# Recommender tower on one core: the dense matmul as stacked fp32r parts, and the last 32 samples with a turned second layer

## The chip, the cores and the metric

The kernel runs on one core of one Trainium2 chip. The metric is device time in microseconds (us), the median of several runs. The profile is one further execution, with its own time and its own span from the first to the last instruction.

## The reference

512 samples, 39 embedding fields of 16 numbers each, looked up in 39 tables. Three compressed interaction layers follow, then a tower of three dense layers, all in fp32:

```
for i, S in enumerate([128, 128, 128]):
    Fk = h.shape[1]
    Wr = Ws[i].reshape(F0, Fk, S)
    out = relu(einsum('bfd,bgd,fgs->bsd', x, h, Wr) + bs[i][None, :, None])
    if i != n_layers - 1:
        h, direct = (out[:, :S // 2], out[:, S // 2:])
    else:
        direct = out
    outs.append(direct)
z = sum(concatenate(outs, axis=1), axis=-1)        # 64 + 64 + 128 = 256 per sample
h = concatenate([z, dense_ctx], axis=1)            # 256 + 16 = 272
h = maximum(h @ W_top1 + b_top1, 0.0)              # 272 -> 512
h = maximum(h @ W_top2 + b_top2, 0.0)              # 512 -> 256
y = h @ W_top3                                     # 256 -> 1
```

## The kernel before, in words

The batch is cut into 16 chunks (`CHUNKS`) of 32 samples (`ROWS`); 32 samples by 16 numbers make the 512 columns (`COLS`) of every tile. For each chunk GpSimd gathers the table rows, SyncE writes them to a scratch in DRAM and reads them back in shifted copies, `x_tiles`. VectorE multiplies pairs of tiles into `z` (`product`, L445, a ring of 8 slots), and TensorE multiplies `z` with the weights into one PSUM bank per layer, `acc[0]` to `acc[2]` (`group`, L657). A group in mode F is done in fp32, which the profile shows as two MATMUL records and two weight loads for each matmul. A group in mode G is done in fp32r: ScalarE writes the high part `z_hi` (`high`, L531), GpSimd the rest `z_lo` (`low`, L403), and TensorE runs three matmuls with high and low parts of the weights, one record each.

All five engines run programs written out by hand, with semaphores between them. What is done in which order is the order of the code of each engine; the loop over chunks is rolled, and the first and last chunks (`PROLOGUE`, `FINAL`) are written apart. Relus and bias of a layer are ScalarE's (`finish0`, `finish1`, `finish2`); VectorE then sums over the 16 numbers of a sample into `pooled01` and `pooled2` (L479, L485).

The tower runs in two parts (`TOWER_PARTS`, L129): part 0 has 480 samples and stands in the last chunk, between its layer 1 and its layer 2; part 1 has the last 32 samples and stands behind everything (`tower`, L682). In both the samples are the columns. The first layer has four blocks of 128 outputs. Each block adds three matmuls: `pooled01` (L695), the 16 dense rows `dense_sb` (L696), `pooled2` (L699). In part 1 the first two of all blocks run ahead, and the third waits for the last sum. ScalarE applies bias and relu (L588). The second layer has two blocks of four matmuls (L719) and ScalarE's relu (L592), the last layer two matmuls with one output row (L724) into `y_acc`. VectorE copies the 512 results (L527), and SyncE writes them out as one row (L384). The parts of part 1 end to end:

```
nc.tensor.matmul(a, wt1_sb[:, 0, at], pooled01[:, b0:b1], start=True, stop=False)
nc.tensor.matmul(a, wt1_dense[:, at], dense_sb[:, b0:b1], start=False, stop=False)
...
dve.wait_ge(y_acc_ready, len(TOWER_PARTS))
nc.vector.tensor_copy(y_sb[:, :], y_acc).then_inc(y_ready, 1)
```

At the start ScalarE's queue issues the loads of all weights (L616 to L633), then ScalarE splits the weights into high parts (L639, L644) and VectorE makes the low ones (L509, L515). ScalarE next places `x_same` (L552), and VectorE makes its first product (L472), once SyncE's loads of the first chunk have landed.

Of the kernel before, what the change touches and what calls it, by code (L numbers as in the profile page):

```python
# [92 lines left out]

class Chunk:
# [80 lines left out]
def build(nc, table, ids, bases, dense, w0, w0_mirror, w1, w2, b0, b1, b2, wt1, bt1, wt2, bt2, wt3, out):  # L175
# [11 lines left out]
    with ctx:  # L187
# [35 lines left out]
        dense_sb = sb("dense_sb", [DIM, BATCH])  # L223
        wt1_sb = sb("wt1_sb", [128, 2, 512])
        wt1_dense = sb("wt1_dense", [DIM, 512])
        wt2_sb = sb("wt2_sb", [128, 4, 256])
        wt3_sb = sb("wt3_sb", [128, 2])
        bt1_sb = sb("bt1_sb", [128, 4])
# [3 lines left out]
        top2 = x_tiles[:, 4:6, :]  # L232
        y_sb = sb("y_sb", [1, BATCH])

# [7 lines left out]
        h2 = ps("h2")  # L242

# [17 lines left out]
        top_loaded = sem("top_loaded")  # L261
        w0_summed = sem("w0_summed")
# [35 lines left out]
        def _(sp):  # L298
# [83 lines left out]
            iteration(Chunk(CHUNKS - 2), False)  # L382
            sp.wait_ge(y_ready, 1)
            sp.dma_start(out.rearrange("b a -> a b"), y_sb[:, :]).then_inc(out_written, 16)  # L384
            sp.wait_ge(out_written, 16)
# [58 lines left out]
        def _(dve):  # L444
# [55 lines left out]
            nc.vector.memset(mirror[:, :, :], 0.0).then_inc(mirror_cleared, 1)  # L500

# [23 lines left out]
            pool2(CHUNKS - 1)  # L525
            dve.wait_ge(y_acc_ready, len(TOWER_PARTS))
            nc.vector.tensor_copy(y_sb[:, :], y_acc).then_inc(y_ready, 1)  # L527

        @block.scalar
        def _(act):  # L530
# [46 lines left out]
            def finish2(c, run=None):  # L577
                act.wait_ge(z_used, made(c, len(GROUPS) - 1, run))

                nc.scalar.activation(direct2[:, :], acc[2][:, :], ACT.Relu, bias=bias[2][:, :])\  # L580
                    .then_inc(direct2_ready, 1)

            def tower_relus(part):
# [6 lines left out]
                for m in range(2):  # L590
                    act.wait_ge(top2_acc_ready, 2 * part + m + 1)
                    nc.scalar.activation(top2[:, m, b0:b1], top_acc(part, m)[:, b0:b1], ACT.Relu,  # L592
                                         bias=bt2_sb[:, m:m + 1]).then_inc(top2_ready, 1)

            def iteration(i, run=None, first=False):
                for g in range(len(GROUPS)):
# [7 lines left out]
                    if g == (END1 if run == FINAL else AFTER1):  # L604
                        finish1(i)
                        if run == FINAL:
                            act.wait_ge(top_loaded, 16 * 7)
# [20 lines left out]
            act.dma_start(wt1_dense[:, :], wt1[256:, :]).then_inc(top_loaded, 16)  # L628
# [4 lines left out]
            act.dma_start(dense_sb[:, :], dense).then_inc(top_loaded, 16)  # L633
# [23 lines left out]
        def _(pe):  # L657
# [24 lines left out]
            def tower(part):  # L682

                b0, b1 = TOWER_PARTS[part]
                pe.wait_ge(top_loaded, 16 * 7)

                pe.wait_ge(pooled01_ready, b1 // ROWS)
                if part:

                    pe.wait_ge(top2_ready, 2 * part)  # L690

                def without_layer2(m):
# [3 lines left out]
                    nc.tensor.matmul(a, wt1_dense[:, at], dense_sb[:, b0:b1], start=False, stop=False)  # L696
# [5 lines left out]
                if part:  # L702
# [13 lines left out]
                pe.wait_ge(top1_ready, 4 * part + 4)  # L716
# [5 lines left out]
                for m in range(2):  # L722
                    pe.wait_ge(top2_ready, 2 * part + m + 1)
# [81 lines left out]
```

## Time and profile before

| | us |
|---|---|
| median of 3 runs | 675.09 |
| lowest and highest | 674.06, 675.12 |
| profiled execution | 672.91 |
| its span | 671.1 |
| TensorE matmul busy | 627.0 (93%) |
| GpSimd busy | 493.3 (74%) |
| VectorE busy | 461.0 (69%) |
| TensorE weight loads busy | 348.5 (52%) |
| ScalarE busy | 244.1 (36%) |

The profile calls the engines PE (TensorE), PEld (its weight loads), DVE (VectorE), ACT (ScalarE), POOL (GpSimd) and SP (SyncE); a q behind a name is the engine's queue of instructions or DMAs. Matmuls are pipelined and the length of a record is modelled, so the distance from start to start is the better measure of what one costs. Bracketed behind a row is how long the engine was idle before it, and what ended that.

### The profile page before, as it was taken

To read this page: it belongs to the slowest core of one execution; us is meant where nothing else is said; L and a number is where in the kernel's file an instruction comes from. 1 tells how busy PE (TensorE), PEld (TensorE's weight loads), DVE (VectorE), ACT (ScalarE), POOL (GpSimd) and SP (SyncE) were. 2 spreads that over 40 slices of the span, in tenths; PEclk is the share of its full clock that TensorE was granted. 3 is DMA by queue.
4 is the path that set the end of the run, shared out by engine and by line. 5 is a ranking of instruction groups with operands and counts; after the bars stand their busy time and mean duration, and the time that the engine had idled before them with its cause. 6 is when DMAs were issued, how large, how long until landed. Compare 5 with 4: busy or idle time off the path is not lost.

```text
span 671.1 us, 7079 instructions
## 1 busy us (share of the span) xinstructions
PE 627.0 (93%) x1848; PEld 348.5 (52%) x1848; DVE 461.0 (69%) x432; ACT 244.1 (36%) x298; POOL 493.3 (74%) x324
## 2 busy tenths in 40 slices
PE   0078999999999999999999999999999999999998
PEld 0025464656555564646555565646465555656346
DVE  2255786959595976869594968778595949686510
ACT  1121432515251524426152515334261525252231
POOL 6434897969788887879697888888796979557042
PEclk9988999999999999999999999999999999999998
DMA  7674553626364555536264646446262646450000
GB/s 256 174 222 140 191 163 121 193 79 194 121 209 142 195 156 179 168 87 210 83 207 125 209 142 195 156 167 180 91 201 75 202 142 210 139 188 0 0 1 0
DMA packets 76807, 99.18 MB, mean 148 GB/s; under 512 B 28117, under 2 KB 31317, under 8 KB 76544
## 3 DMA queue, kind: packets, MB, share of 16 engines
q1 hardware_dynamic: 69378, 93.30, 42.7%
q10 hardware_dynamic: 2302, 4.52, 2.0%
q0 software_dynamic: 5120, 1.29, 1.9%
q8 instruction: 2, 0.03, 0.0%
q14 instruction: 5, 0.04, 0.0%
HBM read 97.80 MB, written 5.47 MB: 154 GB/s over the span
## 4 chain that ended last, share of the span: by engine, by line
PE 88%; issue 6%; POOL 5%; POOLq 0%; ACT 0%; DVE 0%
PE acc L677 84%; POOL gathered_x L399 4%; PE top_acc L719 1%; POOL z_lo L408 1%; PE top_acc L696 1%; PE top_acc L699 1%; PE top_acc L695 1%; POOLq L394 0%; PE acc L724 0%; ACT x_tiles L588 0%; DVE y_sb L527 0%; PE x_same L695 0%; PE acc L695 0%; PE acc L696 0%; PE x_same L696 0%
## 5 line engine op out<-in xcount | busy, mean ns | idle before, releaser
L677 PE MATMUL acc<-z,w_raw 128*128 128x512 f32 (+1 forms) x928 | 423.9, 597 | 35.4 <-DVE z L472 35.4
L472 DVE TENSOR_TENSOR z<-x_tiles,h 128x1024 f32<-128x1024 f32 x320 | 369.5, 1218 | 122.1 <-ACT h L555 99.8
L408 POOL TENSOR_TENSOR z_lo<-z,z_hi 128x1024 fp32r<-128x1024 f32 x144 | 339.1, 2389 | 87.3 <-ACT z_hi L541 87.2
L677 PEld LDWEIGHTS acc<-z,w_raw 128*128 128x128 f32 (+1 forms) x928 | 177.4, 191 | 210.6 <-issue 191.8
L541 ACT ACTIVATE z_hi<-z 128x1024 fp32r<-128x1024 f32 x144 | 152.2, 1058 | 141.9 <-DVE z L472 138.9
L399 POOL DMA_INDIRECT gathered_x<-table_dram,rows_now x160 | 151.3, 946 | 69.1 <-issue 69.1
L677 PE MATMUL acc<-z_hi,w_lo 128*128 128x512 f32 x288 | 164.9, 572 | 5.1 <-POOL z_lo L408 5.1
L677 PE MATMUL acc<-z_lo,w_hi 128*128 128x512 f32 x288 | 115.3, 401 | 0.0
L555 ACT ACTIVATE h<-acc,bias 64x512 f32<-64x512 f32 x64 | 41.4, 647 | 196.2 <-PE acc L677 195.3
L472 DVE TENSOR_TENSOR z<-x_tiles,x_same 117x1024 f32<-117x1024 f32 x64 | 67.1, 1085 | 55.8 <-DMA x_tiles<-x_scratch 39.1
L677 PE MATMUL acc<-z_hi,w_hi 128*128 128x512 f32 x256 | 102.1, 399 | 0.0
L677 PEld LDWEIGHTS acc<-z_hi,w_lo 128*128 128x128 f32 x288 | 54.8, 190 | 45.7 <-issue 28.0
L677 PEld LDWEIGHTS acc<-z_hi,w_hi 128*128 128x128 f32 x256 | 48.9, 191 | 36.1 <-issue 29.9
L677 PEld LDWEIGHTS acc<-z_lo,w_hi 128*128 128x128 f32 x288 | 54.6, 190 | 13.0
L552 ACT ACTIVATE x_same<-x_same_in 117x512 f32<-117x512 f32 x16 | 9.6, 602 | 44.1 <-DMA x_same_in<-x_scratch 44.1
L555 ACT ACTIVATE direct<-acc,bias 64x512 f32<-64x512 f32 x32 | 21.8, 682 | 0.8
L485 DVE TENSOR_REDUCE pooled<-direct 128x512 f32 (+1 forms) x16 | 10.9, 679 | 11.4 <-ACT direct L580 11.4
L580 ACT ACTIVATE direct<-acc,bias 128x512 f32<-128x512 f32 x16 | 11.0, 688 | 9.9 <-PE acc L677 9.5
L479 DVE TENSOR_REDUCE pooled<-direct 128x512 f32 (+1 forms) x16 | 10.9, 680 | 0.0
L719 PE MATMUL top_acc<-x_tiles,wt_sb 128*128 128x480 f32 (+1 forms) x32 | 9.3, 449 | 1.1 <-ACT x_tiles L588 1.1
L391 POOL TENSOR_TENSOR rows_now<-ids_sb,bases_sb 128x10 int32<-128x10 int32 x16 | 3.4, 214 | 7.9 <-DMA x_scratch<-gathered_x 5.4
L719 PEld LDWEIGHTS top_acc<-x_tiles,wt_sb 128*128 128x128 f32 x32 | 5.4, 216 | 5.0 <-issue 3.0
(38 smaller groups left out, 44.9 us busy)
## 6 DMA issues: line engine op xcount, KB each, us to landing
x_tiles<-x_scratch SPq DMA_DIRECT2D x64, 512.0 KB, 5.1
x_tiles<-x_scratch SPq DMA_DIRECT2D x32, 1024.0 KB, 5.3
x_tiles<-x_scratch SPq DMA_DIRECT2D x16, 768.0 KB, 7.8
x_tiles<-x_scratch SPq DMA_DIRECT2D x32, 128.0 KB, 6.8
x_scratch<-x_scratch SPq DMA_DIRECT2D x16, 234.0 KB
x_same_in<-x_scratch SPq DMA_DIRECT2D x48, 78.0 KB
gathered_x<-table_dram,rows_now POOLq DMA_INDIRECT x160, 2.3
w_raw<-w_dram ACTq DMA_DIRECT2D x2, 1280.0 KB, 7.7
```

The source lines that it names most:

```text
L399: nc.gpsimd.indirect_dma_start(gathered_x[0:n, g, :], None, table, bass.IndirectOffsetOnAxis(ap=rows_now[0:n, g:g + 1], axis=0)).then_inc( ...
L408: nc.gpsimd.tensor_tensor(z_lo[0:k, q, 0:n, :], z[0:k, s, 0:n, :], z_hi[0:k, q, 0:n, :].bitcast(F32), ALU.subtract)\
L472: nc.vector.tensor_tensor(z[0:k, s, 0:n, :], in0, h.unsqueeze(1).broadcast_to([k, n, COLS]), ALU.mult).then_inc(z_ready, 1)
L479: nc.vector.tensor_reduce(pooled01[:, bass.ds(i * ROWS, ROWS)], direct01[:, :].rearrange("p (r d) -> p r d", d=DIM), AX.X, ALU.add).then_i ...
L485: nc.vector.tensor_reduce(pooled2[:, bass.ds(i * ROWS, ROWS)], direct2[:, :].rearrange("p (r d) -> p r d", d=DIM), AX.X, ALU.add).then_inc ...
L541: nc.scalar.activation(z_hi[0:k, q, 0:n, :], z[0:k, s, 0:n, :], ACT.Copy)\
L552: nc.scalar.activation(x_same[0:PAIR_ROWS, :], x_same_in[:, :], ACT.Copy).then_inc(x_same_ready, 1)
L555: nc.scalar.activation(dst, acc[layer][p0:p0 + HALF, :], ACT.Relu, bias=bias[layer][p0:p0 + HALF, :]).then_inc(done, 1)
L580: nc.scalar.activation(direct2[:, :], acc[2][:, :], ACT.Relu, bias=bias[2][:, :])\
L677: final = nc.tensor.matmul(acc[layer][:, :], w, of, start=(first and t == j and u == 0), stop=(last and t == j + n - 1 and u == len(parts) ...
L695: nc.tensor.matmul(a, wt1_sb[:, 0, at], pooled01[:, b0:b1], start=True, stop=False)
L719: last = nc.tensor.matmul(top_acc(part, m)[:, b0:b1], wt2_sb[:, t, 128 * m:128 * (m + 1)], top1[:, t, b0:b1], start=(t == 0), stop=(t == 3))
```

## The change

The dense input of the tower's first layer, 16 rows, becomes 80 rows: high part, low part and high part again at rows 0, 32 and 64, with zeros between. Its weights are stacked as high, high and low. One fp32r matmul of 80 rows then gives the three products, where one fp32 matmul of 16 rows stood. The stacks are made at the start: VectorE clears two places in ring slot 0 of `z`, ScalarE's queue loads dense and weights three times each, ScalarE writes the high parts (two activations over 80 rows), and VectorE makes the low parts at two places of 16 rows.

For the last 32 samples the second layer is turned round: the relus of the first layer are the stationary operand (128 rows by 32 samples), `wt2_sb` is the moving one with 256 columns, so samples are partitions of the result `last_acc`. A matmul of one row of ones adds the bias. The relu, the product with the last layer's weights and the row sum are one VectorE instruction with `accum_out`. The results of the 480 samples are written first, those of the 32 by a DMA of their own. The last relu of layer 2 and its sum are done in two halves of 256 columns.

```diff
+DENSE_AT, DENSE_ROWS = (0, 32, 64), 64 + DIM
+TOP_LOADS = 7
...
+        dense_raw, wt1_raw = z[0:DENSE_ROWS, 0, 0, :], z[0:DENSE_ROWS, 0, 1, :]
...
+        last_acc = acc[2][0:ROWS, 0:256]
...
             sp.wait_ge(y_ready, 1)
-            sp.dma_start(out.rearrange("b a -> a b"), y_sb[:, :]).then_inc(out_written, 16)
-            sp.wait_ge(out_written, 16)
+            sp.dma_start(out[0:b0, :].rearrange("b a -> a b"), y_sb[:, 0:b0]).then_inc(out_written, 16)
+            sp.wait_ge(y_ready, 2)
+            sp.dma_start(out[b0:b1, :], y_last[:, :]).then_inc(out_written, 16)
+            sp.wait_ge(out_written, 32)
...
             nc.vector.memset(mirror[:, :, :], 0.0).then_inc(mirror_cleared, 1)
+            nc.vector.memset(dense_raw, 0.0).then_inc(dense_cleared, 1)
+            nc.vector.memset(wt1_raw, 0.0).then_inc(dense_cleared, 1)
+            nc.vector.memset(ones[:, :], 1.0).then_inc(ones_ready, 1)
...
+            dve.wait_ge(dense_high, 2)
+            for parts, raw, at in ((dense_parts, dense_raw, DENSE_AT[1]), (wt1_parts, wt1_raw, DENSE_AT[2])):
+                low_rows = slice(at, at + DIM)
+                nc.vector.tensor_tensor(parts[low_rows, :], raw[low_rows, :], parts[low_rows, :].bitcast(F32),
+                                        ALU.subtract).then_inc(dense_ready, 1)
+            dve.wait_ge(dense_ready, 2)
...
-            pool2(CHUNKS - 1)
-            dve.wait_ge(y_acc_ready, len(TOWER_PARTS))
+
+            for half in range(2):
+                dve.wait_ge(direct2_ready, CHUNKS + half)
+                nc.vector.tensor_reduce(
+                    pooled2[:, BATCH - ROWS + half * ROWS // 2:BATCH - ROWS + (half + 1) * ROWS // 2],
+                    direct2[:, half * COLS // 2:(half + 1) * COLS // 2].rearrange("p (r d) -> p r d", d=DIM),
+                    AX.X, ALU.add).then_inc(pooled2_ready, 1)
+            dve.wait_ge(y_acc_ready, 1)
             nc.vector.tensor_copy(y_sb[:, :], y_acc).then_inc(y_ready, 1)
+            dve.wait_ge(top_loaded, 16 * TOP_LOADS)
+            dve.wait_ge(y_acc_ready, 2)
+            nc.vector.scalar_tensor_tensor(weighted, last_acc, 0.0, wt3_all[:, :], ALU.max, ALU.mult,
+                                           accum_out=y_last[:, :]).then_inc(y_ready, 1)
...
+                if run == FINAL:
+                    for half in (slice(0, COLS // 2), slice(COLS // 2, COLS)):
+                        nc.scalar.activation(direct2[:, half], acc[2][:, half], ACT.Relu, bias=bias[2][:, :])\
+                            .then_inc(direct2_ready, 1)
+                    return
...
-            act.dma_start(dense_sb[:, :], dense).then_inc(top_loaded, 16)
+            act.dma_start(wt3_all[:, :], wt3_row.broadcast_to([ROWS, 256])).then_inc(top_loaded, 16)
+            act.dma_start(bt2_sb_row[:, :], bt2_row).then_inc(top_loaded, 16)
+            act.wait_ge(dense_cleared, 2)
+            for at in DENSE_AT:
+                act.dma_start(dense_raw[at:at + DIM, :], dense).then_inc(dense_loaded, 16)
+                act.dma_start(wt1_raw[at:at + DIM, :], wt1[256:, :]).then_inc(dense_loaded, 16)
...
+            act.wait_ge(dense_loaded, 16 * 6)
+            for parts, raw in ((dense_parts, dense_raw), (wt1_parts, wt1_raw)):
+                nc.scalar.activation(parts[:, :], raw, ACT.Copy).then_inc(dense_high, 1)
             place_same(0)
...
-                    nc.tensor.matmul(a, wt1_dense[:, at], dense_sb[:, b0:b1], start=False, stop=False)
+                    nc.tensor.matmul(a, wt1_parts[:, at], dense_parts[:, b0:b1], start=False, stop=False)
...
-                    pe.wait_ge(pooled2_ready, b1 // ROWS)
+                    pe.wait_ge(pooled2_ready, CHUNKS + 1)
                     for m in range(4):
                         add_layer2(m)
+
+                    nc.tensor.matmul(last_acc, ones[:, :], bt2_sb_row[:, :], start=True, stop=False)
+                    for t in range(4):
+                        pe.wait_ge(top1_ready, 4 + t + 1)
+                        last = nc.tensor.matmul(last_acc, top1[:, t, b0:b1], wt2_sb[:, t, :],
+                                                start=False, stop=(t == 3))
+                    last.then_inc(y_acc_ready, 1)
+                    return
```

The end of TensorE's program in the kernel before (each row is a MATMUL, output<-inputs and its shape):

```order
L695 MATMUL x_same<-pooled,wt_sb 128x32
L696 MATMUL x_same<-dense_sb,wt_dense 128x32
L699 MATMUL top_acc<-pooled,wt_sb 128x32 x2
L699 MATMUL acc<-pooled,wt_sb 128x32
L699 MATMUL x_same<-pooled,wt_sb 128x32
L719 MATMUL top_acc<-x_tiles,wt_sb 128x32 x8
L724 MATMUL acc<-x_tiles,wt_sb 1x32 x2
```

and after the change, where L764 is the bias and L767 the turned second layer:

```order
L749 MATMUL x_same<-pooled,wt_sb 128x32
L750 MATMUL x_same<-dense_parts,wt_parts 128x32
L753 MATMUL top_acc<-pooled,wt_sb 128x32 x2
L753 MATMUL acc<-pooled,wt_sb 128x32
L753 MATMUL x_same<-pooled,wt_sb 128x32
L764 MATMUL acc<-bt_sb_row,ones 32x256
L767 MATMUL acc<-wt_sb,x_tiles 32x256 x4
```

Ten matmuls of 32 columns became five of 256, and the last layer's are gone.

The start of ScalarE's program after the change, from the load of the second layer's bias to the placing of `x_same` (L593); `z` is ring slot 0, used for the raw dense rows and weights:

```order
L677 DMA bt_sb<-bt_dram 128x2
L678 DMA wt_all<-wt_row_dram 32x256
L679 DMA bt_sb_row<-bt_row_dram 1x256
L682 DMA z<-dense_dram 16x512
L683 DMA z<-wt_dram 16x512
...
L694 ACTIVATE w_lo<-w_raw 64x128
L698 ACTIVATE dense_parts<-z 80x512
L698 ACTIVATE wt_parts<-z 80x512
L593 ACTIVATE x_same<-x_same_in 117x512
```

Eight DMA issues stand ahead of the splits where the load of `dense_sb` stood, and two activations stand between the splits and `x_same`.

## Rows read from the trace of the kernel before

**Rows 1.** The page, part 4: the chain that ended last, shares of the span
```profile
PE 88%; issue 6%; POOL 5%; POOLq 0%; ACT 0%; DVE 0%
```

**Rows 2.** Timeline, tensor engine in the tower's first part; start, length, instruction, idle before
```profile
631.18 0.97 PE L695 MATMUL top_acc<-pooled,wt_sb 128*128 128x480 f32 x2
...
632.08 0.29 PEld L696 LDWEIGHTS top_acc<-dense_sb,wt_dense 16*128 16x128 f32 x2 [0.70 <-issue]
...
633.99 0.97 PE L695 MATMUL top_acc<-pooled,wt_sb 128*128 128x480 f32 x2
...
637.71 3.49 PE L719 MATMUL top_acc<-x_tiles,wt_sb 128*128 128x480 f32 x8 [0.75 <-ACT x_tiles L588]
...
638.21 0.19 PEld L719 LDWEIGHTS top_acc<-x_tiles,wt_sb 128*128 128x128 f32 x1 [0.21 <-issue]
...
639.82 0.19 PEld L719 LDWEIGHTS top_acc<-x_tiles,wt_sb 128*128 128x128 f32 x1 [0.21 <-issue]
```

**Rows 3.** Timeline, fp32r matmuls of layer 2 of the last chunk
```profile
659.17 0.40 PE L677 MATMUL acc<-z_hi,w_hi 128*128 128x512 f32 x1
...
661.27 0.39 PE L677 MATMUL acc<-z_lo,w_hi 128*128 128x512 f32 x1
```

**Rows 4.** Timeline, VectorE beside the tower's first part
```profile
636.26 0.68 DVE L479 TENSOR_REDUCE pooled<-direct 128x32 f32<-128x512 f32 x1
```

**Rows 5.** Timeline, from the last group's end to the output
```profile
661.50 0.30 PE L695 MATMUL top_acc<-pooled,wt_sb 128*128 128x32 f32 x2
...
661.70 0.69 ACT L580 ACTIVATE direct<-acc,bias 128x512 f32<-128x512 f32 x1 [9.53 <-PE acc L677]
...
662.42 0.69 DVE L485 TENSOR_REDUCE pooled<-direct 128x32 f32<-128x512 f32 x1 [11.40 <-ACT direct L580]
...
664.08 0.63 PE L699 MATMUL top_acc<-pooled,wt_sb 128*128 128x32 f32 x4
...
664.55 0.39 PE L699 MATMUL acc<-pooled,wt_sb 128*128 128x32 f32 x2
...
665.20 0.29 ACT L588 ACTIVATE x_tiles<-x_same,bt_sb 128x32 f32<-128x32 f32 x1
...
665.54 2.61 PE L719 MATMUL top_acc<-x_tiles,wt_sb 128*128 128x32 f32 x16 [0.38 <-ACT x_tiles L588]
...
668.82 0.68 DVE L527 COPY y_sb<-acc 1x512 f32<-1x512 f32 x1 [5.72 <-PE acc L724]
...
669.53 0.26 SPq L384 DMA_DIRECT2D out_dram<-y_sb  x1
```

**Rows 6.** Windows near the end: stretch, length, busy of five engines, clock, DMA, GB/s
```profile
666.00:667.00 1.00, 1.00 (x10) 1.00 (x9) 0.00 (x0) 0.29 (x1) 0.00 (x0) 0.84 0.00 0
667.00:668.00 1.00, 1.00 (x6) 1.00 (x5) 0.00 (x0) 0.00 (x0) 0.00 (x0) 0.50 0.00 0
```

**Rows 7.** DMA issues: out<-in, queue, count, size, us to landing
```profile
w_raw<-w_dram ACTq DMA_DIRECT2D x2, 1280.0 KB, 7.7
...
x_scratch<-gathered_x SPq DMA_DIRECT2D x16, 6.0 KB, 4.8
...
dense_sb<-dense_dram ACTq DMA_DIRECT2D x1, 32.0 KB, 6.9
...
bases_sb<-bases_dram SPq DMA_DIRECT2D x1, 5.0 KB, 1.7
...
wt_sb<-wt_dram ACTq DMA_DIRECT2D x1, 1.0 KB, 10.2
```

**Rows 8.** Timeline, the start: ScalarE's issues and the first products
```profile
10.23 2.56 ACTq L632 DMA_DIRECT2D bt_sb<-bt_dram  x1
...
12.81 0.62 ACTq L633 DMA_DIRECT2D dense_sb<-dense_dram  x1
...
28.36 0.60 ACT L552 ACTIVATE x_same<-x_same_in 117x512 f32<-117x512 f32 x1 [9.69 <-DMA x_same_in<-x_scratch]
...
31.40 2.47 DVE L472 TENSOR_TENSOR z<-x_tiles,x_same 117x1024 f32<-117x1024 f32 x2 [12.10 <-DMA x_tiles<-x_scratch]
```

More of the change, by code:

```diff
@@ L172, with build @@
 assert len(GROUPS) % RING == 0
-def build(nc, table, ids, bases, dense, w0, w0_mirror, w1, w2, b0, b1, b2, wt1, bt1, wt2, bt2, wt3, out):
+def build(nc, table, ids, bases, dense, w0, w0_mirror, w1, w2, b0, b1, b2, wt1, bt1, wt2, bt2, bt2_row, wt3, wt3_row, out):
     ctx = ExitStack()
@@ L222, in build @@
         pooled2 = sb("pooled2", [128, BATCH])
-        dense_sb = sb("dense_sb", [DIM, BATCH])
+        dense_parts = sb("dense_parts", [DENSE_ROWS, BATCH], F32R)
+        wt1_parts = sb("wt1_parts", [DENSE_ROWS, 512], F32R)
+        dense_raw, wt1_raw = z[0:DENSE_ROWS, 0, 0, :], z[0:DENSE_ROWS, 0, 1, :]
         wt1_sb = sb("wt1_sb", [128, 2, 512])
-        wt1_dense = sb("wt1_dense", [DIM, 512])
         wt2_sb = sb("wt2_sb", [128, 4, 256])
         wt3_sb = sb("wt3_sb", [128, 2])
+        wt3_all = sb("wt3_all", [ROWS, 256])
+        bt2_sb_row = sb("bt2_sb_row", [1, 256])
+        ones = sb("ones", [1, ROWS])
         bt1_sb = sb("bt1_sb", [128, 4])
@@ L232, in build @@
         top2 = x_tiles[:, 4:6, :]
+        weighted = x_tiles[0:ROWS, 6, 0:256]
         y_sb = sb("y_sb", [1, BATCH])
+        y_last = sb("y_last", [ROWS, 1])
         acc = {0: ps("acc0"), 1: ps("acc1"), 2: ps("acc2")}
@@ L261, in build @@
         top_loaded = sem("top_loaded")
+        dense_cleared = sem("dense_cleared")
+        dense_loaded = sem("dense_loaded")
+        dense_high = sem("dense_high")
+        dense_ready = sem("dense_ready")
+        ones_ready = sem("ones_ready")
         w0_summed = sem("w0_summed")
@@ L589, in tower_relus @@
                                          bias=bt1_sb[:, m:m + 1]).then_inc(top1_ready, 1)
-                for m in range(2):
-                    act.wait_ge(top2_acc_ready, 2 * part + m + 1)
+                for m in range(0 if part else 2):
+                    act.wait_ge(top2_acc_ready, m + 1)
                     nc.scalar.activation(top2[:, m, b0:b1], top_acc(part, m)[:, b0:b1], ACT.Relu,
@@ L606, in iteration @@
                         if run == FINAL:
-                            act.wait_ge(top_loaded, 16 * 7)
+                            act.wait_ge(top_loaded, 16 * TOP_LOADS)
                             tower_relus(0)
@@ L684, in tower @@
                 b0, b1 = TOWER_PARTS[part]
-                pe.wait_ge(top_loaded, 16 * 7)
+                pe.wait_ge(top_loaded, 16 * TOP_LOADS)
                 pe.wait_ge(pooled01_ready, b1 // ROWS)
                 if part:
-                    pe.wait_ge(top2_ready, 2 * part)
+                    pe.wait_ge(top2_ready, 2)
+                    pe.wait_ge(ones_ready, 1)
                 def without_layer2(m):
@@ L715, in tower @@
                         add_layer2(m)
-                pe.wait_ge(top1_ready, 4 * part + 4)
+                pe.wait_ge(top1_ready, 4)
                 for m in range(2):
@@ L722, in tower @@
                 for m in range(2):
-                    pe.wait_ge(top2_ready, 2 * part + m + 1)
+                    pe.wait_ge(top2_ready, m + 1)
                     last = nc.tensor.matmul(y_acc[:, b0:b1], wt3_sb[:, m:m + 1], top2[:, m, b0:b1],
@@ L793 @@
         "bt2": a["b_top2"].reshape(2, 128).T, "wt3": a["W_top3"].reshape(2, 128).T,
+        "bt2_row": a["b_top2"].reshape(1, 256), "wt3_row": a["W_top3"].reshape(1, 256),
     }
```

2 lines of the change are left out of this document (1 added, 1 removed).

## The prediction

> **What bounds the kernel now.** I read the chain that ended last first: 88% of the span is TensorE [rows 1]. So work taken from TensorE shortens the kernel one for one, wherever nothing else then arrives late. The change touches TensorE in two stretches only, so I read the timeline there. In the tower's first part (480 samples) the engine runs without a stop: four equal quarters, each of three fp32 matmuls [rows 2]. From the end of the last group, at 661.50, the rest is one serial tail: ScalarE, VectorE, TensorE's first layer, ScalarE, TensorE's second layer, ScalarE, the last layer, VectorE, the output [rows 5]. The clock windows of that tail [rows 6], the DMA landings [rows 7] and the start [rows 8] are there to bound what the change adds. The sum is made against the profiled execution, 672.91 us with a span of 671.1; it lies 2.2 us below the median of the runs, 675.09.
>
> **Part 0 of the tower: minus 3.9 us.** A quarter starts at 631.18 and the next at 633.99, so it takes 2.81 us [rows 2]. A matmul of 480 columns in fp32 is read from the second layer: its loads, two to a matmul, start at 638.21 and, four later, at 639.82, so 1.61 / 4 = 0.403 for each half and 0.806 for the matmul [rows 2]. Three of them are 2.42; the other 0.39 is what the quarter loses around the 16-row dense matmul. The row for its loads shows it: TensorE's loader had been idle 0.70 before it, while between loads of 128 rows it is idle 0.21, the next load running beside the matmul before [rows 2]. So two changes between 16 and 128 rows cost some 0.2 each. The change makes the dense matmul one fp32r matmul of 80 rows. In the last groups nine steps of fp32r matmuls with 512 columns lie between 659.17 and 661.27, so 0.233 each [rows 3], and 480 columns take 0.218. If the 80-row load is covered as the 128-row ones are, a quarter is 2 x 0.806 + 0.218 = 1.83, a saving of 0.98; four give 3.9. If it stays uncovered like the 16-row one, a quarter is 2.22 and four give 2.35. I take the first: 80 rows are over half the array, and the nearest rows in kind are those of 128. The page "TensorE: Matmul & The Clock Gate" of the Trainium skill (section The mechanism) says that a weight load overlaps matmuls in flight only when its row group differs; the loads of 128 rows beside matmuls of 128 rows speak against it here, and by it the 80-row load would gain no cover, which is the first rival below.
>
> Nothing else gets late through this. VectorE has filled its eight slots and summed by 636.26 + 0.68 = 636.94 [rows 4], and the second layer of part 0, which starts at 637.71 [rows 2], has over 6 us more to go, so groups that start 3.9 us earlier find their products. The relus between are not late either: each has one quarter in hand, 1.83, against 0.69 for a relu of 512 columns [rows 5].
>
> **Part 1, first layer: minus 0.9.** Before, eight matmuls of 32 columns start at 661.50 and the four that need the last pooled sum at 664.08: 0.645 for a pair [rows 5]. A 32-column matmul of 128 rows takes (664.55 - 664.08) / 2 = 0.235 where its neighbours go to other banks, and 2.61 / 8 = 0.33 in the second layer [rows 5]. The fp32r one is one half of such a matmul, 0.12 to 0.16. Four pairs are then 1.4 to 2.0, so TensorE is ready at 662.9 to 663.5. The pooled sum must be there too: ScalarE takes 0.69 for 512 columns and 0.29 for 32 [rows 5], 0.83 ns a column, so half a tile is 0.48 and both are done at 661.70 + 0.96 = 662.66. Half of VectorE's 0.69 is between 0.34 and 0.69; I take 0.42, which ends at 663.1. The halving thus gains next to nothing over the 663.11 of before: it pays the fixed part twice. Both paths meet at 663.2, a saving of 0.9, between 0.6 and 1.0.
>
> **Part 1, second and last layer: minus 1.45.** Before, from 664.08 to the copy's start at 668.82, 4.74 us [rows 5]. Now: four matmuls at 0.235 are 0.94; then the bias matmul and four of 256 columns, each 0.806 x 256 / 480 = 0.43, are 2.15; then 0.2 until VectorE starts. That is 3.3. The relus hide: the last one ends at 665.20 + 0.29, which is 1.41 after 664.08 [rows 5], and the matmul that needs it is due 2.66 after. The bias matmul runs while the first relu does. It gains 1.45 at the full clock. If the clock stands at 1.2 GHz for these five, they cost 2.15 more and the stretch is 0.7 longer than before.
>
> **VectorE's last step: minus 0.2.** The copy took 0.68 for 512 columns [rows 5]; 256 columns with a multiply and a sum lie between half of that and all of it. I take 0.45. The early copy of 480 samples has TensorE's second layer to hide under.
>
> **Output: plus 0.1.** Now 32 rows of 4 bytes go last, not one row of 2 KB. From the issue at 669.53 to the span's end, 671.1, are 1.57 [rows 5]. In quiet queues 5 KB in 40-byte rows landed in 1.7, the near bound; 64-byte rows written to DRAM under load took 4.8, the far one [rows 7]. I take plus 0.1, from 0 to plus 3.2. [...]
>
> **Start: 0.** ScalarE issued DMAs until 12.81 + 0.62 = 13.43, then worked 5.24 us until its idle time of 9.69 before 28.36 [rows 8]. The change takes two issues out and adds eight; at 0.6 each they end at 17.0, the splits at 22.3. The last dense load lands 6.9 after its issue [rows 7], at 23.9; two activations like the 0.60 one end at 25.1, 3.3 before ScalarE is needed. VectorE adds two subtractions of 512 columns, at most 0.69 each, and is done at 26.5, 4.9 before its first product at 31.40, ahead of which it sat idle 12.1 [rows 8]. Its three new memsets stand ahead of a wait that is already long. The queues carry 161 KB more in this time; 1280 KB took 7.7 us [rows 7], so it can push the scratch writes by at most 1.0. If the cover of ScalarE or VectorE goes, every microsecond later than these is one on the path.
>
> **Sum:** 3.9 + 0.9 + 1.45 + 0.2 - 0.1 = 6.35 less, 666.6 for the profiled execution; against the median, 675.09 - 6.35 = **668.7 us**.
>
> **Rivals.**
> - The 80-row load stays uncovered (0.20). For it: the same gap of 0.70 each time the rows change. Against: 80 rows fill more than half the array. It takes 3.9 - 2.35 = 1.55 back, and up to 0.3 in part 1: 670.4.
> - The clock falls inside the tail (0.15). The window from 666 to 667 has 0.84 and the next 0.50 [rows 6], so TensorE fell from 2.4 to 1.2 GHz at 666.7, 5.2 us after the last full matmul. The new tail ends its matmuls 1.7 + 3.1 = 4.8 us after that one, just inside. If it falls earlier by a hop, the 256-column matmuls pay for it where 32-column ones paid little: up to 2.15, so 670.9.
> - The start eats the gain (0.03), the side on which the kernel gets slower. One issue in the old list took 2.56, not 0.6, as its queue was full [rows 8]. If all six dense loads are issued at that pace, they end at 13.4 + 6 x 2.56 = 28.7; landing 10.2 later, as the load issued while the queue was full did [rows 7], they are there at 38.9. Two activations and the placing of x_same, 0.6 each, follow, and the first product starts at 40.7, not 31.4: 9.3 later, 678.0. It costs anything once the last load lands after 29.6, and it makes the kernel slower from 35.9. Against it: the issue right after the stalled one took 0.62.
> - A part of that (0.05): some microseconds lost at the start or in the output write, 671 to 675.
>
> **How the numbers follow.** The forecast has 0.57. Its own range is 667.5 to 669.9: 0.6 for the tail's terms, and the rest for runs that differ by 1 us (674.06 to 675.12). The range to hold 8 in 10 takes in the first two rivals: 667.5 to 671.3. What a measurement of this kernel can tell from no change is 0.2%, 1.35 us; faster by more than that are the forecast, both first rivals and part of the last, 0.95; within it 0.02, slower 0.03.
>
> **What would show it.** Right: quarters of 1.83 in part 0, and the loader's gap before the 80-row load some 0.2 or less; the last group ending 3.9 earlier; the pooled sum's second half at 1.6 after that end; five 256-column matmuls at 0.43 with the clock at 1.00; DVE's last step near 0.45; the first product still at 31.4. Wrong: a gap of 0.7 before the dense load, matmuls of 0.86 in the tail, a first product after 32.5, or over 2 us from the last issue to the end.

## The result, and the profile after

The changed kernel takes 673.16 us (median of 22 runs, 670.75 to 674.34) where the kernel before took 675.23 (22 runs beside them): a ratio of 0.9963, with an interval of 0.9953 to 0.9973. It is faster, by 2.1 us and not by the 6.35 of the forecast. The profiled execution took 673.86 us with a span of 671.5, 0.4 more span than that of the kernel before. It is one of the longer of its 22 runs and the one of before was one of the shortest, and the experiments show where the two differ. Time and span also don't move together: over its 22 runs the changed kernel's time lies 2.3 to 2.9 above its span, where the kernel before has 1.8 to 1.9 in 57 runs.

The page of the changed kernel, TensorE's busy time and the chain that ended last [rows 1]:

```profile
PE 620.7 (92%) x1830; PEld 345.0 (51%) x1830; DVE 463.5 (69%) x440; ACT 245.1 (37%) x299; POOL 494.7 (74%) x324
...
PE 87%; issue 6%; POOL 6%; POOLq 0%; DVE 0%; ACT 0%; DVEq 0%
```

TensorE is busy 6.3 us less (it was 627.0), close to the 6.25 that the forecast's three terms for TensorE add up to. The first quarter of part 0 of the tower, on TensorE and its loader [rows 2]:

```profile
628.88 0.97 PE L749 MATMUL top_acc<-pooled,wt_sb 128*128 128x480 f32 x2
...
629.29 0.19 PEld L750 LDWEIGHTS top_acc<-dense_parts,wt_parts 80*128 80x128 f32 x1 [0.21 <-issue]
629.32 0.76 PE L750 MATMUL top_acc<-dense_parts,wt_parts 80*128 80x480 f32 x1
...
630.72 0.97 PE L749 MATMUL top_acc<-pooled,wt_sb 128*128 128x480 f32 x2
```

A quarter is 630.72 - 628.88 = 1.84. The loader is idle 0.21 before the 80-row load, as before the 128-row ones, and it runs beside the matmul. Part 0 and layer 2 together, from the tower's first matmul to the end of the last group, took 660.95 - 628.88 = 32.07, where they took 661.50 - 625.57 = 35.93. But they start 3.3 us later. The start [rows 8]:

```profile
14.85 1.12 ACTq L682 DMA_DIRECT2D z<-dense_dram  x1
...
17.91 0.44 ACTq L683 DMA_DIRECT2D z<-wt_dram  x1
...
23.45 0.35 SPq L328 DMA_DIRECT2D x_scratch<-gathered_x  x1
...
24.51 0.61 ACT L698 ACTIVATE wt_parts<-z 80x512 fp32r<-80x512 f32 x1
...
31.67 0.60 ACT L593 ACTIVATE x_same<-x_same_in 117x512 f32<-117x512 f32 x1 [6.54 <-DMA x_same_in<-x_scratch]
...
34.31 2.41 DVE L494 TENSOR_TENSOR z<-x_tiles,x_same 117x1024 f32<-117x1024 f32 x2 [7.76 <-DMA x_tiles<-x_scratch]
```

L328 is the last of three writes of the first chunk to the scratch. In the kernel before it is L309:

```profile
20.28 0.50 SPq L309 DMA_DIRECT2D x_scratch<-gathered_x  x1
```

It was issued at 20.28 before, and at 23.45 now; what stands behind it is late by about as much, and the first product starts at 34.31, not 31.40. ScalarE is not what is late: it has made the stacks by 25.12 and waits until 31.67. The tail, from the last group's end [rows 5], and the clock in it [rows 6]:

```profile
660.95 0.30 PE L749 MATMUL top_acc<-pooled,wt_sb 128*128 128x32 f32 x2
...
661.66 0.78 DVE L559 TENSOR_REDUCE pooled<-direct 128x16 f32<-128x256 f32 x2 [11.21 <-ACT direct L622]
...
662.50 0.63 PE L753 MATMUL top_acc<-pooled,wt_sb 128*128 128x32 f32 x4
...
663.50 0.94 PE L764 MATMUL acc<-bt_sb_row,ones 1*32 1x256 f32 x2
...
664.38 3.23 PE L767 MATMUL acc<-wt_sb,x_tiles 128*32 128x256 f32 x8
...
667.72 0.41 DVE L567 SCALAR_TENSOR_TENSOR x_tiles<-acc,wt_all 32x256 f32<-32x256 f32 x1 [4.69 <-PE acc L767]
668.07 0.07 DVE L567 DVE_READ_ACCUMULATOR x_tiles<-acc,wt_all 32x1 f32 x1
668.16 0.34 SPq L406 DMA_DIRECT2D out_dram<-y_last  x1
```

```profile
663.00:664.00 1.00, 1.00 (x8) 0.59 (x7) 0.03 (x1) 0.90 (x4) 0.00 (x0) 0.83 0.01 2
664.00:665.00 1.00, 1.00 (x4) 0.36 (x3) 0.00 (x0) 0.00 (x0) 0.00 (x0) 0.50 0.00 0
667.00:668.00 1.00, 0.60 (x3) 0.12 (x1) 0.28 (x1) 0.00 (x0) 0.00 (x0) 0.96 0.00 0
```

The first layer takes 1.55, not 2.58. Then TensorE falls to 1.2 GHz at about 663.7 (0.83 in the window from 663, 0.50 in the next), and the matmuls of 256 columns cost 0.85 each: the last step of VectorE starts 5.22 after the add of the last sum, where it was 4.74. The span ends at 671.5, 3.34 after the issue of the output, where it was 1.57. So the tail is 10.55 us long and not 9.60.

The stretches of all profiled executions, each from start to start in their timelines, in us. "Write" is when the first chunk's third write is issued; "tower" runs from the first product to the tower's first matmul; "groups" from there to the last group's end; then the first layer of part 1, the stretch from the add of the last sum to VectorE's last step, that step with all behind it to the issue of the output, and from that issue to the end.

| kernel | write | first product | tower | groups | layer 1 | layers 2, 3 | VectorE | output |
|---|---|---|---|---|---|---|---|---|
| before | 20.28 | 31.40 | 594.2 | 35.93 | 2.58 | 4.74 | 0.71 | 1.57 |
| e10, before again | 20.40 | 32.53 | 594.5 | 35.94 | 2.58 | 5.76 | 0.70 | 1.60 |
| after | 23.45 | 34.31 | 594.6 | 32.07 | 1.55 | 5.22 | 0.44 | 3.34 |
| e11, after again | 22.45 | 33.48 | 595.8 | 32.06 | 1.54 | 3.59 | 0.44 | 3.99 |
| e1 | 23.00 | 34.02 | 594.0 | 35.93 | 2.58 | 5.06 | 0.71 | 1.57 |
| e12 | 23.27 | 34.51 | 594.4 | 35.92 | 2.58 | 6.47 | 0.71 | 1.52 |
| e2 | 22.14 | 33.72 | 594.4 | 32.04 | 1.66 | 4.06 | 0.71 | 1.52 |
| e3 | 20.84 | 32.93 | 593.8 | 35.95 | 2.58 | 3.58 | 0.45 | 3.83 |
| e4 | 22.49 | 34.02 | 596.2 | 32.07 | 1.54 | 4.41 | 0.45 | 1.44 |
| e5 | 21.94 | 32.01 | 596.1 | 32.06 | 1.54 | 3.58 | 0.45 | 3.30 |
| e6 | 23.28 | 33.31 | 595.7 | 32.06 | 1.55 | 3.58 | 0.68 | 1.51 |
| e7 | 21.79 | 33.67 | 596.1 | 32.06 | 2.26 | 3.47 | 0.45 | 3.60 |
| e8 | 21.03 | 33.08 | 594.8 | 32.06 | 1.55 | 4.32 | 0.68 | 1.49 |
| e9 | 20.52 | 31.38 | 593.9 | 32.07 | 1.55 | 3.58 | 0.68 | 1.49 |

### The profile page after: what moved, and what is told of

Same layout as the page of the kernel before. It is cut to its first block, busy times and chain, and to the rows that moved or that the text cites. A ratio compares the mean times of both kernels' runs of the same rounds, so it can differ in the third digit from the quotient of the medians.

```text
span 671.5 us, 7061 instructions
## 1 busy us (share of the span) xinstructions
PE 620.7 (92%) x1830; PEld 345.0 (51%) x1830; DVE 463.5 (69%) x440; ACT 245.1 (37%) x299; POOL 494.7 (74%) x324
## 4 chain that ended last, share of the span: by engine, by line
PE 87%; issue 6%; POOL 6%; POOLq 0%; DVE 0%; ACT 0%; DVEq 0%
PE acc L730 84%; POOL gathered_x L421 4%; POOL z_lo L430 1%; PE top_acc L781 1%; PE top_acc L753 1%; PE top_acc L749 0%; PE acc L767 0%; POOLq L416 0%; PE acc L786 0%; PE top_acc L750 0%; PE acc L764 0%; DVE pooled L559 0%; ACT x_tiles L634 0%; ACT direct L622 0%; DVE x_tiles L567 0%
## 5 line engine op out<-in xcount | busy, mean ns | idle before, releaser
L730 PE MATMUL acc<-z_lo,w_hi 128*128 128x512 f32 x288 | 113.9, 396 | 0.0
L593 ACT ACTIVATE x_same<-x_same_in 117x512 f32<-117x512 f32 x16 | 9.7, 603 | 44.1 <-DMA x_same_in<-x_scratch 38.5
L534 DVE TENSOR_TENSOR w_lo<-w_raw,w_hi 128x256 fp32r<-128x256 f32 (+1 forms) x9 | 2.8, 389 | 9.9 <-ACT w_hi L689 9.9
```

What stands on the lines that cost most here:

```text
L593: nc.scalar.activation(x_same[0:PAIR_ROWS, :], x_same_in[:, :], ACT.Copy).then_inc(x_same_ready, 1)
L730: final = nc.tensor.matmul(acc[layer][:, :], w, of, start=(first and t == j and u == 0), stop=(last and t == j + n - 1 and u == len(parts) ...
```

## The experiments

### The parts alone: e1 to e4

**e1**, the kernel before with the stack's work at the start (two clearings, six loads, two activations, two subtractions):

```diff
+            act.wait_ge(dense_cleared, 2)
+            for at in DENSE_AT:
+                act.dma_start(dense_raw[at:at + DIM, :], dense).then_inc(dense_loaded, 16)
+                act.dma_start(wt1_raw[at:at + DIM, :], wt1[256:, :]).then_inc(dense_loaded, 16)
...
+            for parts, raw in ((dense_parts, dense_raw), (wt1_parts, wt1_raw)):
+                nc.scalar.activation(parts[:, :], raw, ACT.Copy).then_inc(dense_high, 1)
```

> The kernel before, with only the work that the change adds at the start (two memsets, six loads into ring slot 0, two activations over 80 rows, two subtractions); nothing reads its results. Theory A, the start is dear: the first product and the first matmul start some 3 us later than in the kernel before, as in the profile of the change, and the median is 3 us longer. Theory B, the late start in that profile was mostly chance: the medians differ by 2.07 where part 0 gave 3.86 and the tail took 0.95, so the start is worth 0.8 us; median plus 0 to 1.2.

676.81 us beside 674.70, ratio 1.0034 (1.0018 to 1.0050): plus 2.1, between the two theories. The third write, in the timeline of e1:

```profile
23.00 0.35 SPq L319 DMA_DIRECT2D x_scratch<-gathered_x  x1
```

It is nearly as late as in the changed kernel. So the start is dear by itself, with nothing else changed. The write waits for the gathers that GpSimd issues. The last of them, in the kernel before and in e1:

```profile
15.50 0.99 POOL L399 DMA_INDIRECT gathered_x<-table_dram,rows_now  x1 [0.30 <-issue]
```

```profile
15.64 0.92 POOL L409 DMA_INDIRECT gathered_x<-table_dram,rows_now  x1 [0.30 <-issue]
```

GpSimd is done with it at 16.49 before and at 16.56 in e1, so its issuing is not what is late, and VectorE's added clearings, which end by 2.9, don't hold it up. The write follows 3.8 us later before and 6.4 us later in e1: the gathers land later. Over all profiles this distance is 3.2 to 4.0 in the five that have none of these loads (before, e10, e3, e8, e9) and 4.7 to 6.4 in the nine that have six or more. From 19 to 20 us the DMA engines are idle before, and busy 0.77 of the time in e1.

**e2**, the stacked dense matmul with its start, the tail as before:

```diff
-                    nc.tensor.matmul(a, wt1_dense[:, at], dense_sb[:, b0:b1], start=False, stop=False)
+                    nc.tensor.matmul(a, wt1_parts[:, at], dense_parts[:, b0:b1], start=False, stop=False)
```

> Only the stacked dense matmul with its start; the second and last layer, the last sum and the output as before. Part 0 gives 3.9, the first layer of part 1 up to 1.0. Theory A (start 3): median 1.9 us shorter than before. Theory B (start 0.8): 4.1 us shorter. In both its last issue to the end of the span is 1.6 us, as before.

670.78 beside 674.70, ratio 0.9950 (0.9935 to 0.9964): 3.9 shorter, and so 1.8 more than the whole change gives. Groups and first layer are 4.8 shorter in the table. The output takes 1.52. Theory B's number came out, though e1 gave the start more than B's 0.8; both intervals are some 1 us wide to each side, so e2 doesn't size the start.

**e3**, the turned second layer, the row sum, the halved last sum and the separate output, with the dense matmul of before:

```diff
-        dense_parts = sb("dense_parts", [DENSE_ROWS, BATCH], F32R)
-        wt1_parts = sb("wt1_parts", [DENSE_ROWS, 512], F32R)
+        dense_sb = sb("dense_sb", [DIM, BATCH])
+        wt1_dense = sb("wt1_dense", [DIM, 512])
```

> Only the turned second layer, the row sum on VectorE, the halved last sum and the separate output; the dense matmul stays fp32 with 16 rows, no work at the start but two small loads. If output and clock are what the tail loses (plus 1.8 for the output, plus 0.5 for the matmuls at 1.2 GHz, minus 0.3 for VectorE): 1.5 to 2.5 us longer than before. Rival, only the start loses and the tail gains as forecast: 1.5 us shorter.

677.33 beside 674.70, ratio 1.0050 (1.0031 to 1.0069): 2.6 longer, just over the 1.5 to 2.5 expected. The new tail makes the kernel slower. Its end, and its span:

```profile
666.79 1.91 PE L753 MATMUL acc<-wt_sb,x_tiles 128*32 128x256 f32 x8
668.82 0.41 DVE L558 SCALAR_TENSOR_TENSOR x_tiles<-acc,wt_all 32x256 f32<-32x256 f32 x1 [4.09 <-PE acc L753]
...
669.27 0.34 SPq L405 DMA_DIRECT2D out_dram<-y_last  x1
```

```profile
core 0: 673.1 us, clock 0.991
```

Here the clock held and the four matmuls ran at 0.43 each, and still the output ended 673.1 - 669.27 = 3.83 after its issue. The output is the loss, the clock isn't needed for it. Its price doesn't end with the span either: the six runs' times lie 2.9 to 3.3 above their spans, where the kernel before has 1.8.

**e4**, the changed kernel with the last output from one partition; it leaves the last 32 results out:

```diff
-            sp.dma_start(out[b0:b1, :], y_last[:, :]).then_inc(out_written, 16)
+            sp.dma_start(out[b0:b1, :].rearrange("b a -> a b"), y_sb[:, b0:b1]).then_inc(out_written, 16)
```

> The changed kernel, its last output written as one row of 32 numbers from one partition (what is in y_sb there), not 32 rows of 4 bytes from 32 partitions; so the last 32 results are left out. If the 32 small rows are the price: from issue to the end of the span 1.6, not 3.3 us, and 1.8 us shorter than the changed kernel, so 3.9 shorter than before. Rival, it is a second DMA behind a first that costs: still 3.3, and 2.1 shorter than before.

668.25 beside 674.70, ratio 0.9905 (0.9889 to 0.9921). Its last issue and its span:

```profile
668.66 0.26 SPq L406 DMA_DIRECT2D out_dram<-y_sb  x1
```

```profile
core 0: 670.1 us, clock 0.987
```

From issue to end 1.44. The same number of bytes to DRAM, on the same queue with the same DMA ahead: as one row of 128 bytes 1.44, as 32 rows of 4 from 32 partitions 3.34. The time outside the span goes back too, to 1.8 in each run. In 113 runs of kernels that end on one row it is 1.8 to 1.9, and in 53 that end on the column 2.3 to 3.3 (2.57 in the median of the changed kernel), so the column costs that kernel another 0.75 there. The medians say 6.45 under the kernel before where I had expected 3.9; the output explains 1.9 and 0.7 beyond the 2.1 of the change, and 1.7 stay unexplained in this one comparison of seven runs (the profiled execution itself took 671.94).

### Mending the start and the output: e5 to e9

**e5**, the six loads behind the splits:

```diff
-            act.wait_ge(dense_cleared, 2)
-            for at in DENSE_AT:
-                act.dma_start(dense_raw[at:at + DIM, :], dense).then_inc(dense_loaded, 16)
-                act.dma_start(wt1_raw[at:at + DIM, :], wt1[256:, :]).then_inc(dense_loaded, 16)
             act.wait_ge(w0_summed, 1)
...
+            act.wait_ge(dense_cleared, 2)
+            for at in DENSE_AT:
+                act.dma_start(dense_raw[at:at + DIM, :], dense).then_inc(dense_loaded, 16)
+                act.dma_start(wt1_raw[at:at + DIM, :], wt1[256:, :]).then_inc(dense_loaded, 16)
             act.wait_ge(dense_loaded, 16 * 6)
```

> The changed kernel, its six dense loads issued behind ScalarE's splits of the weights, so some 5 us later, not ahead of them. Theory: the start is late because these loads share the DMA engines with the first chunk's gathers and scratch writes, while ScalarE's and VectorE's added work is hidden. Then the third scratch write, issued at 20.3 in the kernel before and at 22.1 to 23.5 with the start work, is back near 20.5 to 21, the first product at 31.4 to 33 instead of 34, and the median 1 to 2 us under the changed kernel (1.5 to 2.5 % of a per cent apart: ratio to before about 0.994). Rival, the added issues and work on ScalarE and VectorE delay the start: no gain or a loss of up to 3.

671.92 beside 675.58, ratio 0.9948 (0.9933 to 0.9964): 3.7 shorter than before. The first of the loads, the third write and the first product:

```profile
18.03 0.32 ACTq L694 DMA_DIRECT2D z<-dense_dram  x1
...
21.94 0.35 SPq L328 DMA_DIRECT2D x_scratch<-gathered_x  x1
...
32.01 1.22 DVE L494 TENSOR_TENSOR z<-x_tiles,x_same 117x1024 f32<-117x1024 f32 x1 [6.01 <-DMA x_tiles<-x_scratch]
```

The loads start 3.2 later than in the changed kernel, the write goes 1.5 earlier, the product 2.3 earlier, with all of ScalarE's and VectorE's added work still there. That work isn't the price in the changed kernel either: its ScalarE and VectorE sat idle 6.54 ahead of `x_same` and 7.76 ahead of the first product, until DMAs had landed. So the loads ahead of the writes are the likely cost. How much their place is worth is not sized: e5's interval (0.9933 to 0.9964) and the changed kernel's (0.9953 to 0.9973) overlap. The write is as late in e7 (21.79), with the loads ahead; only the product is earlier than in all eight profiles with the loads ahead (33.3 to 34.5). The write is not back at the expected 20.5 to 21, but the loads still start before it.

**e12**, e1 with twelve loads, to see whether their bytes are the price:

```diff
+            for at in DENSE_AT:
+                act.dma_start(z[at:at + DIM, 1, 0, :], dense).then_inc(dense_loaded, 16)
+                act.dma_start(z[at:at + DIM, 1, 1, :], wt1[256:, :]).then_inc(dense_loaded, 16)
```

> The kernel of e1 (before, with the change's start work) with twelve loads of 32 KB, not six, the second six into ring slot 1. Theory, the loads on the DMA engines are the cost: the third scratch write another 1 to 2 later than the 23.0 of e1's issue, the first product at 35 to 36, the median 1.5 to 2.5 longer than e1 (3.5 to 4.5 over before). Rival, the cost is a fixed one (the stalled issues, ScalarE's work): within 0.7 us of e1.

677.29 beside 675.47, ratio 1.0020 (1.0003 to 1.0037): 1.8 over before, where e1 was 2.1 over. The last load and the third write:

```profile
19.18 0.44 ACTq L658 DMA_DIRECT2D z<-wt_dram  x1
...
23.27 0.35 SPq L319 DMA_DIRECT2D x_scratch<-gathered_x  x1
```

Twice the loads move the write from 23.00 to 23.27. My theory in the form "bytes on the queues" falls, and the rival's number came out (within 0.7 us of e1). The write varies by more than that among kernels with the same start (21.79 to 23.45), and the median shows no growth either. What would fit e1, e5 and e12 together is the place of a load: the second six are issued last, from 16.8 to 19.2, and add next to nothing. No run tests that by itself.

**e6**, the output as a row by one transpose:

```diff
+                                           accum_out=y_last[:, 0:1]).then_inc(y_summed, 1)
+            dve.wait_ge(y_summed, 2)
+            nc.vector.transpose(y_row[:, :], y_last[:, :]).then_inc(y_ready, 1)
...
+            sp.dma_start(out[b0:b1, :].rearrange("b a -> a b"), y_row[0:1, :]).then_inc(out_written, 16)
```

> The changed kernel; VectorE turns the column of the last 32 results into a row by one 32x32 transpose, and one row of 128 bytes is written. From the last issue to the end of the span 1.5 us instead of 3.3 to 3.8; the transpose and its wait cost 0.2 to 0.4; together 1.4 to 1.9 shorter than the changed kernel, so 3.5 to 4 shorter than before. Rival, the write is slow whatever its form: 0.3 longer than the changed kernel.

669.98 beside 675.58, ratio 0.9919 (0.9895 to 0.9942): 5.6 shorter. The output takes 1.51 from issue to end, the transpose 0.24 more on VectorE (table): net 1.6 less than the first profile of the changed kernel (3.34), and 2.2 less than its second (e11, 3.99). The median is 3.5 under the changed kernel where 1.4 to 1.9 were expected; the time outside the span, back at 1.8, is another 0.75 of it. All results are written.

**e7**, TensorE kept busy in the tail:

```diff
                     for m in range(4):
                         without_layer2(m)
+                        nc.tensor.matmul(h1[:, :], w_hi[:, 0, :], z_hi[:, 0, 0, :], start=True, stop=True)
```

> The changed kernel with four idle fp32r matmuls of 512 columns (0.23 each, into a free bank) between the 32-column pairs of the first layer of part 1; the result is the same. Theory: the clock fell in the tail since the engine had only short matmuls after the last group. Then the five matmuls of 256 columns run at 0.43 each in this profile, the pairs take 0.7 more, and the median is up to 1 us shorter than the changed kernel. Rival: the clock falls all the same, or did not fall in most executions, and the median is 0.7 longer.

673.21 beside 675.58, ratio 0.9965 (0.9951 to 0.9979): the same as the changed kernel. One of the four extra matmuls, and the turned layer:

```profile
662.07 0.47 PE L760 MATMUL h<-z_hi,w_hi 128*128 128x512 f32 x1
...
665.53 1.91 PE L768 MATMUL acc<-wt_sb,x_tiles 128*32 128x256 f32 x8
```

The clock held here, but it also held in e3, e5, e6, e9 and e11 without extra matmuls. They cost 2.26 - 1.55 = 0.7 for certain, and give back what a fall costs only where one comes; the median shows no gain. Whether they hold the clock this doesn't tell.

**e8**, the stacks made in the last chunk, from one load each, with e6's output:

```diff
+                    if run == FINAL and g == END1:
+                        for parts in (dense_parts, wt1_parts):
+                            nc.vector.memset(parts[:, :].bitcast(F32), 0.0).then_inc(dense_cleared, 1)
+                        dve.wait_ge(dense_high, 4)
...
+                            nc.vector.tensor_tensor(parts[at:at + DIM, :], raw[:, :], parts[0:DIM, :].bitcast(F32),
+                                                    ALU.subtract).then_inc(dense_ready, 1)
```

> The stacks are made in the last chunk, in ScalarE's and VectorE's idle time of 12 us ahead of the tower, from one load of dense and one of its weights; with the transposed output of e6. If start and output are what the forecast missed, this has part 0's 3.9, the first layer's 1.0, no start but two small loads, and an output of 1.5: 5 to 6.5 us shorter than before (668.5 to 669.7 beside 674.7), less where the clock falls in the tail. Rival, the preparation in the last chunk delays the last groups: less than 3 us shorter.

668.92 beside 675.58, ratio 0.9905 (0.9881 to 0.9928): 6.7 shorter than before, a little more than the 5 to 6.5 expected. Its interval overlaps that of e6, so what the start gave back (1.1 between the medians) is not sized by it.

**e9**, e8 with its four small loads behind the splits:

```diff
-            act.dma_start(wt3_all[:, :], wt3_row.broadcast_to([ROWS, 256])).then_inc(top_loaded, 16)
-            act.dma_start(bt2_sb_row[:, :], bt2_row).then_inc(top_loaded, 16)
-            act.dma_start(wt1_dense[:, :], wt1[256:, :]).then_inc(top_loaded, 16)
-            act.dma_start(dense_sb[:, :], dense).then_inc(top_loaded, 16)
...
+            act.dma_start(wt3_all[:, :], wt3_row.broadcast_to([ROWS, 256])).then_inc(top_loaded, 16)
+            act.dma_start(bt2_sb_row[:, :], bt2_row).then_inc(top_loaded, 16)
+            act.dma_start(wt1_dense[:, :], wt1[256:, :]).then_inc(top_loaded, 16)
+            act.dma_start(dense_sb[:, :], dense).then_inc(top_loaded, 16)
```

> The kernel of e8 with its four small loads (the last layer's weights spread over 32 rows, the bias row, dense, its weights) issued behind ScalarE's splits. Theory, small loads ahead of the splits push the first chunk's scratch writes: the third write near 20, the first product near 32 where e8 had 33.1, the median up to 1 us shorter than e8 (668 beside 675.2 for the kernel before). Rival: the start of e8 is as before already; within 0.4 us of e8.

668.60 beside 675.47, ratio 0.9903 (0.9879 to 0.9927): 6.9 shorter, faster than both kernels of this document, and it can't be told from e8. The start, the making of the stacks, and the end:

```profile
20.52 0.35 SPq L331 DMA_DIRECT2D x_scratch<-gathered_x  x1
...
31.38 2.44 DVE L497 TENSOR_TENSOR z<-x_tiles,x_same 117x1024 f32<-117x1024 f32 x2 [12.48 <-DMA x_tiles<-x_scratch]
```

```profile
617.11 0.63 ACT L660 ACTIVATE wt_parts<-wt_dense 16x512 fp32r<-16x512 f32 x1
...
618.49 0.68 DVE L527 TENSOR_TENSOR wt_parts<-wt_dense,wt_parts 16x512 fp32r<-16x512 f32 x1
...
625.43 0.65 ACT L601 ACTIVATE h<-acc,bias 64x512 f32<-64x512 f32 x1 [7.70 <-PE acc L736]
```

```profile
660.40 1.91 PE L774 MATMUL acc<-wt_sb,x_tiles 128*32 128x256 f32 x8
662.43 0.41 DVE L570 SCALAR_TENSOR_TENSOR x_tiles<-acc,wt_all 32x256 f32<-32x256 f32 x1 [3.05 <-PE acc L774]
...
662.88 0.20 DVE L573 STREAM_TRANSPOSE y_row<-y_last 32x32 f32<-32x32 f32 x1
663.11 0.26 SPq L409 DMA_DIRECT2D out_dram<-y_row  x1
```

```profile
core 0: 664.6 us, clock 0.992
```

The write and the first product are where the kernel before has them. The stacks are done at 619.17, ScalarE is next needed at 625.43, and TensorE needs the stack only at 625.66: the work is hidden with 6 us to spare. The output ends 1.49 after its issue.

### The same kernels once more: e10 and e11

> The kernel before, unchanged, for a second profile. Theory, the profile of before had an early start among its executions (672.91 beside a median of 675.2): the first product between 31.4 and 33, and 594 to 596.5 from there to the tower. Rival, the start is always 31.4.

> The changed kernel, unchanged, for a second profile. Theory: first product at 33.3 to 34.3, output 3.3 to 3.8 from issue to end; the clock in the tail differs from the first profile, so that the stretch from the add of the last sum to VectorE's last step is between 3.6 (2.4 GHz throughout) and 5.2 (1.2 GHz). Rival: it is 5.2 again, and the fall belongs to the kernel.

The second profile of the kernel before took 675.38, 2.5 more than the first. Its first product is 1.1 later, and its second layer shows where another 1.0 is:

```profile
667.00 3.62 PE L719 MATMUL top_acc<-x_tiles,wt_sb 128*128 128x32 f32 x16 [0.38 <-ACT x_tiles L588]
...
671.30 0.68 DVE L527 COPY y_sb<-acc 1x512 f32<-1x512 f32 x1 [6.74 <-PE acc L724]
```

The eight matmuls of the second layer take 3.62 where 2.61 stood [rows 5]; the granted clock from 667 to 669 is 0.50. So the first profile was an execution with an early start and a late fall of the clock. The second profile of the changed kernel has the clock at full through the turned layer: 3.59, not 5.22. The output took 3.99 there, over the 3.3 to 3.8 expected. The fall belongs to the execution, not to the kernel, and it comes in both.

## Why the prediction was wrong

It gave 668.7 us, in a range of 667.5 to 671.3; it was 673.2. By its steps:

- **Part 0, minus 3.9: right.** 35.93 became 32.07, in all nine profiles with the stack. The 80-row load is covered, and the first rival is out. The rule that stood with it, of the Trainium skill's page "TensorE: Matmul & The Clock Gate" (section The mechanism), that a load overlaps only when its row group differs, doesn't agree with the trace: loads of 80 and of 128 rows both ran beside 128-row matmuls, with the loader idle 0.21.
- **Part 1, first layer, minus 0.9: right.** 2.58 became 1.55, 1.03 less, just over the 0.6 to 1.0 of the bounds. The halved last sum gives little, as said: e2 without it takes 1.66.
- **Layers 2 and 3, minus 1.45: the mean came near it by luck, the working was wrong.** The 4.74 was itself partly at 1.2 GHz, as the window of 0.50 in the prediction's own [rows 6] shows, but was taken as the price at the full clock. At the full clock the old stretch is 4.06 (e2) and the new 3.58: 0.5 less. At 1.2 GHz it is 6.47 (e12) to 5.22: 1.25 less. The second rival held that a fall hurts the new form and the old one little; it hurts the old one more. It also took 5.2 us after the last group as the time that TensorE has before the fall. Reckoned from the windows, that distance was 5.2 us in the first profile of before, 3.7 in e10, 2.8 in e12 and 2.7 in the changed kernel. Over the five profiles with the old tail the mean is 5.22, over the eight with the new one (without e7) it is 3.98, so 1.2 less. That depends on how many of them caught a fall: four of the five, three of the eight.
- **VectorE's last step, minus 0.2: right**, 0.27.
- **Output, plus 0.1: the first step that failed.** It measured 3.3 to 4.0 in five profiles against 1.5 to 1.6, so plus 2.05 in the mean, and plus 0.75 outside the span, 2.8 in all. The bounds held it (0 to plus 3.2), but I chose by the row nearest in size, a read of 40-byte rows into SBUF in a quiet queue, where the write of 64-byte rows to DRAM was the nearest in kind. e4 shows that the form of the write is the cause, but not by which mechanism. The Trainium skill's page "DMA: Bandwidth & Descriptors" (section Specifications) says that transfers under 512 bytes are read, modified and written. By itself that doesn't explain the price here: the row of e4 has only 128 bytes and took 1.44, no more than the row of 2 KB (1.52 to 1.60).
- **Start, 0: the second step that failed.** The cover for ScalarE and VectorE was worked out and held: ScalarE had 6.5 us of idle time left. What I bounded too low was the push on the scratch writes. I took it by bytes, 161 KB or at most 1.0 us; in the eight profiles with the loads ahead of the splits the third write is 1.4 to 3.1 later than in the two of before, the first product 1.9 in the mean (33.9 against 32.0), and e1's median 2.1. The gathers that the write waits for land later; the prediction had no term for them.

Together, in means of the profiles: 3.87 + 1.03 + 1.2 + 0.27 - 2.05 - 1.9 = 2.4 shorter within the span, and 1.7 with the 0.75 outside it, against 2.1 measured. Of the prediction's signs of being wrong three came in the first profile: matmuls of 0.86 in the tail, a first product after 32.5, and over 2 us from the last issue to the end. The slower rival had the right place, the start, but the wrong mechanism, a late dense stack. What came is the last rival, to which I had given 0.05 and no mechanism: some microseconds lost at the start or in the output write, 671 to 675. It was both, at some 2.8 us for the output and 2 for the start.

What stays open: the stretch from the first product to the tower. It is 593.8 to 594.8 in nine profiles, and 595.7 to 596.2 in five (e4 to e7, e11), all of kernels that have the stacks made at the start and the new tail; but the first profile of the changed kernel, with both, has 594.6, and e1 and e2 have 594. It lies in the first 90 us: in six profiles (before, after, e2, e4, e5, e10) TensorE is busy without a break from 90 to 600. The sum above leaves it out. By the tower's own start the eight profiles with the loads ahead are 2.7 later than the two of before, not 1.9, and the two of before differ by 1.45 between themselves, so the start is sized only to within about 1 us. Why the loads delay the third write, when it is not by their bytes, is not settled either. That the gathers land later is shown; that it comes from sharing the DMA engines with the loads is argued, not shown.

## What to carry to other kernels

End a kernel on a write of one contiguous row: turning a column of 32 numbers on VectorE costs 0.24 us here, and writing it as 32 rows of 4 bytes costs 2 us within the span and 0.75 outside it. At the start of a kernel, issue only what the first steps need. A load that is needed late had its best place here behind the splits, with its preparation in an idle stretch near its use, though the runs size that gain only roughly. And when one profile is the yardstick for a term of 1 us, look at the clock in that stretch first, and ask what the term is at either level.

## What I had not expected of the hardware

- 128 bytes to DRAM took 3.3 to 4.0 us from issue to the end as 32 rows of 4 bytes, and 1.44 to 1.51 as one row.
- A part of that price lies outside the span: time less span is 1.8 to 1.9 us with one row last and 2.3 to 3.3 with the column.
- Six loads of 32 KB, issued from 14.8 to 17.7 us in e1, moved a write that waits for gathers by 2.7 us; six more behind them moved it by another 0.3, which is within its spread.
- The accumulator of the row sum is read out by an instruction of its own, 0.07 us long, which starts 0.35 us after the sum does.
- The fall of the clock in the tail came in some executions of the same kernel and not in others (5.22 and 3.59 us for the same stretch), and cost the chain of 32-column matmuls up to 2.4 us (4.06 against 6.47).
